# Ternary weight chunks turned by a transposing DMA, and quantised earlier

**Trace summary.** How to read it: one execution, slowest core, us unless ns; L and a number is a source line. 1 busy time by engine, 2 the same in 40 slices (tenths; PEclk the granted TensorE clock), 3 DMA queues, 4 the chain that set the end, 5 groups by cost and what they waited for, 6 DMA issues and landing times.

```text
span 1121.1 us, 20605 instructions
## 1 busy us (share of the span) xinstructions
PE 1044.5 (93%) x7884; PEld 731.6 (65%) x7884; DVE 665.2 (59%) x1207; ACT 478.0 (43%) x808; POOL 288.9 (26%) x153
## 2 busy tenths in 40 slices
PE   4899999999999999999999888888887999999998
PEld 3788888899988888899974333333333455545544
DVE  5444443543251455446369999999998765555551
ACT  3433333321123232321148666666666544444441
POOL 2100000000131101164244444444445522222220
PEclk9899999999999999999999999999999999999999
DMA  7010010142234111232142111111111323333321
GB/s 243 20 39 30 28 47 28 38 144 84 57 132 131 31 39 37 74 116 75 57 169 76 56 56 59 59 62 60 59 56 38 113 65 105 113 111 95 112 75 38
DMA packets 60319, 84.83 MB, mean 76 GB/s; under 512 B 3504, under 2 KB 48560, under 8 KB 60016
## 3 DMA queue, kind: packets, MB, share of 16 engines
q1 hardware_dynamic: 60272, 84.16, 23.7%
HBM read 71.31 MB, written 12.58 MB: 75 GB/s over the span
## 4 chain that ended last, share of the span: by engine, by line
PE 55%; issue 31%; POOL 8%; DVE 3%; ACT 1%; DMA 1%; POOLq 0%; SPq 0%; DVEq 0%; ACTq 0%
PE pj L891 17%; PE pj L709 17%; PE pj L530 12%; POOL acc L441 6%; PE tr L509 5%; PE sc L585 1%; PE sc L607 1%; POOL wpair L426 1%; POOL tern L454 1%; PE pj L842 1%; DMA ctxnat<-in_ctx 1%; DVE xt_lo L1228 1%; PE sc L517 1%; DVE stats L1257 0%; PE pj L786 0%
## 5 line engine op out<-in xcount | busy, mean ns | idle before, releaser
L891 PE MATMUL pj<-hsplit,ternT 128*128 128x512 f16 x1024 | 226.1, 379 | 0.0
L454 POOL TENSOR_TENSOR tern<-ratio,gscale 128x1024 bf16<-128x1024 bf16 x64 | 122.3, 1911 | 332.0 <-DVE ratio L1371 332.0
L709 PE MATMUL pj<-wpair,ot_hi 128*128 128x256 f32 x1024 | 187.3, 285 | 0.3 <-POOL wpair L426 0.2
L891 PEld LDWEIGHTS pj<-hsplit,ternT 128*128 128x128 bf16 x1024 | 99.5, 98 | 113.6
L709 PEld LDWEIGHTS pj<-wpair,ot_hi 128*128 128x128 f32 x1024 | 159.3, 192 | 1.4 <-POOL wpair L426 0.4
L530 PE MATMUL pj<-xt_hi,wpair 128*128 128x512 f32 x512 | 154.9, 405 | 1.9 <-DVE xt_lo L1228 1.9
L842 PE MATMUL pj<-xf_hi,ternT 128*128 128x512 f16 x512 | 154.3, 381 | 0.0
L842 PE MATMUL pj<-xf_lo,ternT 128*128 128x512 f16 x512 | 154.1, 380 | 0.0
L709 PE MATMUL pj<-wpair,ot_lo 128*128 128x256 f32 x512 | 144.8, 283 | 0.0
L1364 DVE TENSOR_REDUCE gsum<-wb 128x16 f32<-128x1024 bf16 x64 | 77.6, 1213 | 67.7 <-ACT wb L1046 67.4
L1134 ACT ACTIVATE ternT<-tr,up 128x128 bf16<-128x128 bf16 x256 | 69.7, 387 | 97.6 <-PE tr L509 97.6
(11 more groups left out here) (139 smaller groups left out, 1387.0 us busy)
## 6 DMA issues: line engine op xcount, KB each, us to landing
wf<-in_L_ffn_W_fc SPq DMA_DIRECT2D x32, 512.0 KB, 3.2
wf<-in_L_ffn_W_proj SPq DMA_DIRECT2D x32, 512.0 KB, 3.9
xs<-in_x SPq DMA_DIRECT2D x2, 2048.0 KB, 13.5
wnat<-in_L_xattn_Wq SPq DMA_DIRECT2D x8, 512.0 KB, 3.3
wnat<-in_L_xattn_Wout SPq DMA_DIRECT2D x8, 512.0 KB, 3.3
xs<-in_x SPq DMA_DIRECT2D x4, 1024.0 KB, 10.6
wnat<-in_L_attn_w_qkv SPq DMA_DIRECT2D x8, 512.0 KB, 4.1
residual_spill<-xs SPq DMA_DIRECT2D x1, 4096.0 KB, 12.3
```

The costliest lines, as they stand in the source:

```text
L454: nc.gpsimd.tensor_tensor(tern[u][:, :, :], ratio[:, :, :], gscale[u][:, :].unsqueeze(2).to_broadcast([P, GR, GROUP]), ALU.mult).then_inc( ...
L709: last = nc.tensor.matmul(part, ot[op][:, k, i * P:(i + 1) * P], wpair[pair % 2][:, :, wp, k, :], start=(k == 0 and op == wp and i % 2 == ...
L891: last = nc.tensor.matmul(pj[s][n][:, :], ternT[u][:, k, :], hsplit[:, blk, part, n * BANK:(n + 1) * BANK], start=(blk == 0 and part == 0) ...
```

**Old kernel.**

| | us |
|---|---|
| median of three runs | 1123.64 |
| the profiled execution | 1122.85 |
| its span in the trace | 1121.1 |
| TensorE busy | 1044.5 (93%) |
| VectorE busy | 665.2 (59%) |
| ScalarE busy | 478.0 (43%) |
| GpSimd busy | 288.9 (26%) |
| DMA, mean over the span | 76 GB/s |
| TensorE's mean granted clock | 0.993 |

**Task.**

```python
def _ternary_weight(w, group_size):
    wb = w.astype(jnp.bfloat16)
    wg = wb.reshape(-1, group_size)
    scale = jnp.clip(jnp.mean(jnp.abs(wg), axis=-1, keepdims=True), 1e-08, None)
    q = jnp.clip(jnp.round(wg / scale), -1.0, 1.0)
    qs = (q * scale).reshape(w.shape).astype(w.dtype)
    return w + jax.lax.stop_gradient(qs - w)
...
w1 = _ternary_weight(W_fc, GROUP)            # 4096 x 1024
h = jnp.einsum('bsd,hd->bsh', x, w1)
h = jnp.square(jax.nn.relu(h))
hn = _rms_norm(h)
w2 = _ternary_weight(W_proj, GROUP)          # 1024 x 4096
return jnp.einsum('bsh,dh->bsd', hn, w2)
...
x = x + _L0_xattn_ref(_layernorm(x), ctx_512, Wq, Wkv_expand, Wout)
x = x + _L0_attn_ref(_layernorm(x), w_qkv, b_qkv, w_fc, b_fc)
x = x + _L0_ffn_ref(_layernorm(x), W_fc, W_proj)
```

**Patch.** The transposes on TensorE and the copies behind them are gone. A scaled chunk is stored to DRAM (`tern_kept`) and read back by a transposing DMA into one of four buffers `ternT`; chunks of the second weight are then multiplied by `up2` on GpSimd, in place. Chunks 0 to 13 are quantised before the feed-forward part: 0 to 6 in the self-attention rounds, 7 to 12 in the output projection's steps, 13 after the last normalisation. In the hidden steps a chunk is made in three steps of four, and after them one in every step until 63 is made. The small operations on row powers run once for four chunks. The second weight's residual reload has two semaphores in turn, and `yT` has a place of its own. Loops over rounds become straight-line code on VectorE, GpSimd, ScalarE and the DMA issuer in part. In the self-attention rounds VectorE's order of `shift_scores` and `take_probs`, and of `scale_probs` and `out_low`, changes too.

```diff
+        tern_kept = nc.dram_tensor("ternary_kept", (CHUNKS, P, D), BF16, kind="Internal").ap()
+        READY = 14
+        RING = 4
+        PROJECTIONS = 4 * NB + 1
+        def made_in(step):
+            full = min(step, HB)
+            if step < HB and step % 4 == 3:
+                return None
+            return READY + full - full // 4 + (step - full)
...
+            def keep_ternary(c):
+                if c >= CHUNKS:
+                    return
+                sp.wait_ge(tern_ready, c + 1)
+                load_w(tern_kept[c], tern[c % 2][:, :, :].rearrange("p g w -> p (g w)"), tern_stored[c % 2])
+            def load_ternary(c):
+                if c >= CHUNKS:
+                    return
+                done = c - RING
+                if 0 <= done < HB:
+                    sp.wait_ge(proj_done, PROJECTIONS + done + 1)
+                elif done >= HB:
...
+                sp.wait_ge(tern_stored[c % 2], 16 * (c // 2 + 1))
+                sp.dma_start_transpose(ternT[c % RING][:, :, :], tern_kept[c]).then_inc(ternT_in[c % RING], 16)
...
+            sp.wait_ge(y_full, 2 * STEPS - 2)
+            for c in range(2):
+                load_ternary(c)
+            keep_ternary(READY - 2)
+            load_wf(READY + 1)
+            sp.wait_ge(bias_added, 4)
+            for c in range(2, RING):
+                load_ternary(c)
             sp.wait_ge(x_added, 2)
             sp.dma_start(spill, xd[:, :, :]).then_inc(x_spilled, 16)
...
+            def feed(c):
+                if c > 0:
+                    load_ternary(c + RING - 1)
+                made = made_in(c)
+                if made is not None:
+                    load_wf(made + 2)
+                    keep_ternary(made - 1)
...
+            def scale_hidden(c):
+                d, q = divmod(c - HB, Q)
+                part = ternT[c % RING][:, :, :]
+                pool.wait_ge(ternT_in[c % RING], 16 * (c // RING + 1))
+                nc.gpsimd.tensor_tensor(part, part, up2[:, q * KD:(q + 1) * KD].unsqueeze(2)
+                                        .to_broadcast([P, KD, P]), ALU.mult).then_inc(ternT_scaled, 1)
...
+            for c in range(CHUNKS - 2):
+                if 2 <= c < HB + 2:
+                    accumulate_square(c - 2)
+                if c + 2 >= HB:
+                    scale_hidden(c + 2)
+                made = made_in(c)
+                if made is not None and made < CHUNKS:
+                    scale_ternary(made, made % 2)
...
-            def ternary_transposes(c, u):
-
-                pe.wait_ge(tern_ready, c + 1)
-                transpose_group([ternflat[u][:, m * P:(m + 1) * P] for m in range(KD)], identb,
-                                lambda t: t[:, :].bitcast(BF16))
...
+            def hidden_product(c, halves, ks=range(KD)):
+                u = c % 2
+                pe.wait_ge(ternT_in[c % RING], 16 * (c // RING + 1))
...
-            def hidden_block(c, u):
-                wait_transposed()
-                ternary_transposes(c + 1, 1 - u)
+            def hidden_block(c):
                 wait_if(pe, h_relu, c - 1)
-                hidden_product(u, (0, 1))
+                hidden_product(c, (0, 1))
...
+            act.wait_ge(x_spilled, 32)
+            for c in range(HB):
+                if c > 0:
+                    high(c - 1)
+                made = made_in(c)
+                if made is not None:
+                    to_bf16(made + 1, (made + 1) % 2)
+                if c > 0:
+                    square(c - 1)
+                if c > 1:
                     act.wait_ge(h_low, c - 1)
-                take_hidden(c, u)
+                take_hidden(c, c % 2)
...
+                    if p == 1 and step < STEPS - 2:
+                        quantise(NB - 1 + step, (step + 1) % 2, True)
...
             def self_round(t, u, attend):
                 mask_scores(1, t - 1)
+                shift_scores(1, t - 1)
                 if attend:
                     take_probs()
-                shift_scores(1, t - 1)
+                scale_probs(1, t - 1)
                 if attend:
                     out_low(t - 2)
-                scale_probs(1, t - 1)
+                quantise(t - 1, 1 - u, True)
...
+            quantise(READY - 1, 1, True)
+            for c in range(HB):
+                if c > 0:
+                    low_hidden(c - 1, (c - 1) % 2)
+                made = made_in(c)
+                if made is not None:
+                    quantise(made, made % 2, made < HB)
+            low_hidden(HB - 1, 1)
```

More of the change, by code:

```diff
@@ L216, in perceiver_layer @@
         x_pair = [sem(f"x_pair{j}") for j in range(4)]
-        x_back, x_spilled = sem("x_back"), sem("x_spilled")
+        x_spilled = sem("x_spilled")
         kdup_in, out_done = sem("kdup_in"), sem("out_done")
         wf_in = [sem(f"wf_in{u}") for u in range(2)]
+        column_back = [sem(f"column_back{u}") for u in range(2)]
+        tern_stored = [sem(f"tern_stored{u}") for u in range(2)]
+        ternT_in = [sem(f"ternT_in{r}") for r in range(4)]
+        ternT_used, ternT_scaled = sem("ternT_used"), sem("ternT_scaled")
         tr_full = [sem(f"tr_full{b}") for b in range(2)]
@@ L332, in _, with load_wf @@
             sp.dma_start(bias_wide[:, :], bfc.partition_broadcast(P)).then_inc(bias_wide_in, 16)
-            for u in range(2):
-                load_w(wf[u][:, :], rows_of(w1, u), wf_in[u])
-            with sp.Fori(2, NB) as t:
-                sp.wait_ge(w_split, t + 1)
[L338 to L344, removed]
+            def load_wf(c):
+                if c >= CHUNKS:
+                    return
+                d, q = divmod(c - HB, Q)
+                wait_if(sp, wb_ready, c - 1)
+                load_w(wf[c % 2][:, :], rows_of(w1, c) if c < HB else w2[cols(d), q * D:(q + 1) * D], wf_in[c % 2])
@@ new lines, in load_w_block @@
+            def load_w_block(t):
+                sp.wait_ge(w_split, t + 1)
+                load_w(wnat[:, :, :], cols_of(wqkv, t) if t < NB else cols_of(wfc, t - NB), wnat_in)
+            for c in range(2):
+                load_wf(c)
+            for t in range(2, NB):
+                load_w_block(t)
+                load_wf(t)
+                if t > 2:
+                    keep_ternary(t - 3)
+            load_w_block(NB)
+            load_wf(NB)
+            keep_ternary(NB - 3)
+            load_w_block(NB + 1)
@@ L346, in _ @@
+            load_w_block(NB + 2)
             sp.wait_ge(q_ready, 2 * NB)
             sp.wait_ge(x_spilled, 16)
+            keep_ternary(NB - 2)
             for j in range(4):
                 back(xd, spill, j)
[L350 to L354, removed]
+                if j == 0:
+                    load_w_block(NB + 3)
+            load_wf(NB + 1)
@@ new lines, in _ @@
+            load_w_block(NB + 4)
+            load_wf(NB + 2)
+            for j in range(3):
+                keep_ternary(NB - 1 + j)
+                load_w_block(NB + 5 + j)
+                load_wf(NB + 3 + j)
+            keep_ternary(READY - 4)
+            load_wf(READY)
+            keep_ternary(READY - 3)
+            sp.wait_ge(y_full, 2 * STEPS - 2)
+            for c in range(2):
+                load_ternary(c)
+            keep_ternary(READY - 2)
+            load_wf(READY + 1)
+            sp.wait_ge(bias_added, 4)
@@ L366, in reload @@
             def reload(d):
-                sp.dma_start(x2[:, :, cols(d)], spill[:, :, cols(d)]).then_inc(x_back, 16)
-            for q in range(Q):
-                load_w2(0, q)
+                sp.dma_start(x2[:, :, cols(d)], spill[:, :, cols(d)]).then_inc(column_back[d % 2], 16)
+            for c in range(HB):
+                feed(c)
             sp.wait_ge(h_relu, HB)
@@ L374, in _ @@
             reload(0)
[L375 to L378, removed]
+            for d in range(NB):
                 for q in range(Q):
[L380 to L383, removed]
+                    feed(HB + d * Q + q)
+                if d > 1:
+                    sp.wait_ge(x_added, d + 1)
+                if d > 0:
+                    reload(d)
+                if d > 1:
+                    sp.dma_start(out_rows[:, :, cols(d - 2)], x2[:, :, cols(d - 2)]).then_inc(out_done, 16)
             sp.wait_ge(x_added, NB + 1)
@@ L467, in _ @@
             add_bias(2)
[L468 to L474, removed]
+            for b in range(4, NB):
+                scale_ternary(NB + b - 5, (b + 1) % 2)
+                split_out(b)
+                if b == 5:
+                    add_bias(3)
+            scale_ternary(READY - 3, 1)
+            scale_ternary(READY - 2, 0)
             pool.wait_ge(w_split, 2 * NB + 1)
             normalise(2, xd)
-            scale_ternary(2, 0)
+            scale_ternary(READY - 1, 1)
             pool.wait_ge(x_hi, 4 + 3 * 2 * TT)
             nc.gpsimd.memset(acc[:, :], 0.0).then_inc(acc_done, 1)
[L481 to L495, removed]
+            for c in range(CHUNKS - 2):
[6 more added lines that the diff above has]
```

(110 more changed lines are left out.)

62 lines of the change are left out of this document (34 added, 28 removed).

**Estimate beforehand.** VectorE was taken to bound the hidden stage and TensorE the second; savings of 67 and 17 us, less 6 given back, made 1123.6 - 84 + 6 = 1046 us, range 1026 to 1085.

**Outcome.** Change in run time: -4.2%.

The changed kernel takes 1077.53 us (median of four runs, 1075.76 to 1077.84) beside 1123.49 us before, a ratio of 0.9583 with a 95% interval of 0.9569 to 0.9597. The profiled execution took 1077.84 us, its span is 1076.1 us, 45.0 us less than before.

The account below looks back on a forecast made before the run.

Parts of the forecast that it names:

- The hidden stage becomes 32 x 7.1 = 227 us, 67 saved: First feed-forward half: with VectorE at 7.1 us a step, about TensorE's need, 294 us would become 227, 67 saved.
- the 5.3 us of quantising a chunk: Hidden stage: VectorE's quantising, 5.3 us of about 8.4 us a step, would run in three steps of four.
- The second stage becomes 32 x 7.07 = 226 us, 17 saved: Second feed-forward half: TensorE, without ternary transposes, would need 7.07 us a chunk, so 243 us becomes 226, 17 saved.
- Six microseconds given back ahead of the stages: Before the feed-forward products: 6 us lost to a denser VectorE queue in attention and first transposed chunks beside the 4 MB spill.
- The way to slower, transposing transfers of 10 us one after another: Feed-forward part: 64 serial transfers would need 640 us, not 537, ending near 1226 us; one chance in ten.

**Why the prediction was right in its direction and short on one term.**

The main cause of the measured 46 us is that VectorE, which set the pace of the hidden stage before, has less to do in each of its steps: that stage lost 43.8 us (294.5 to 250.7), the second lost 7.7, and the time ahead of them grew by 6.2. Undoing the parts one after another, in this order, priced the 43.8: 20.9 us is quantising that happens earlier or is spread (with it alone undone the hidden stage took 271.6 us and the kernel 1092.0), 11.3 us is that the small row-power operations run once for four chunks (undone as well: 282.9 and 1103.7), and 11.6 us is left for the path through DRAM and the transposing transfer with what else of the rewrite stayed in that kernel, six chunks quantised ahead instead of two among it. This last kernel's steady step took 9.17 us, 9.22 before: without transposes on TensorE and copies on ScalarE the step that VectorE paced was hardly shorter, and the 11.6 us lie at the two ends of the stage.

*The hidden stage becomes 32 x 7.1 = 227 us, 67 saved, from spreading the quantising and taking the transposes away.* This is the step that failed: 250.7 us were measured, 7.83 us a step. The work was not priced too low: TensorE needs 6.91 us a step, and VectorE was busy 194.2 us in the stage, 6.1 a step where 7.1 were forecast. What failed was to take the busier engine's work for the pace. In the changed kernel a chain of waits closes over two steps: ScalarE's hidden block, VectorE's low half and quantising, GpSimd's scaling and, behind it in GpSimd's program, the accumulation of squares, which frees the one `sq` buffer for ScalarE's next square; one turn in the trace took 16.9 us, the one before it 14.8, so about 7.9 us a step. Moving that accumulation one step earlier in GpSimd's program, with all work kept, brought the hidden stage to 227.2 us and the kernel to 1050.6 us. So the missing 23.5 us was an order on an engine that is busy half of the time there (128.3 of 250.7 us). TensorE's clock, 0.97 in the stage and 1.00 with the accumulation moved, follows the waits and is not shown to cost time: with idle transposes put on TensorE it was 0.99, and the stage took 250.9 us.

That the time still fell inside the range is partly luck. The sum had no term for sharing the row-power operations, which it counted in full in the 5.3 us of quantising a chunk, and their sharing gave 11.3 us of the 43.8. With the quantising late, running them for every chunk cost the kernel 11.7 us (1092.0 to 1103.7); if it cost as much on top of the whole change, which no run shows, that would have taken 1089 us, beyond the range's 1085.

*The second stage becomes 32 x 7.07 = 226 us, 17 saved.* In its steady part this held: a column of four chunks took 28.5 us (30.3 before), 7.12 a chunk. With eight idle transposes a chunk put back on TensorE the column was 30.3 us again, the stage 10.9 us longer and the hidden stage unchanged (250.9). The stage as a whole saved 7.7 us, because its first column took 38.1 us where it would have been 28.5. TensorE was through with that column after 34.2 us (834.75 to 868.94): it waited twice 2.2 us for GpSimd to scale a chunk, and 32 matmuls behind the second wait took 8.77 us, where 7.07 is usual, with the clock at 0.96 from 840 to 880 us. GpSimd was late because both scalings stood in its program behind the ternary scaling of a later chunk, which waited for VectorE (2.58 and 4.97 us); no transfer held it there. ScalarE then took the product 3.8 us late, of which the next column, 26.5 us, gave 2 back. With the accumulation moved TensorE was through after 29.6 us (809.30 to 838.87).

*Six microseconds given back ahead of the stages.* The reasons given were a denser VectorE queue in attention and the first transposed chunks beside the 4 MB spill. Right in size, 6.2 us, and half right in its reason: all of it goes with quantising early, since with that undone the feed-forward part began at 577.3 us, 0.5 us sooner than before. The transposed chunks beside the spill, which that kernel has too, showed no cost.

*The way to slower, transposing transfers of 10 us one after another.* It did not come. They landed 3.4 us after issue (3.0 to 5.3), one or two in a step of 7.8 us, and no wait of TensorE was put down to them; GpSimd, which scales the second weight's chunks as they land, waited 35.4 us for them in all, without holding up the steady columns. The Trainium skill's 1309 ns for one 128x128 block ("VectorE: DVE Perf Modes", section "The three transpose paths") is therefore no rate to multiply by eight blocks; the trace disagrees with that estimate of 10.5 us. The Trainium skill's 261 GB/s for transposing transfers ("DMA: Bandwidth & Descriptors", section "Latency and other measured facts"), an estimate of 1 us for 256 KB, is well under the 3.4 us measured; issue to landing is what a kernel has to cover.

The sum, term by term: 1123.6 - 84 + 6 = 1046 us forecast; 23.2 us less was saved in the hidden stage (43.8, not 67) and 9.3 less in the second (7.7, not 17), which gives the 1077.5 measured to within 1.2 us.

**What to carry to other kernels.**

When the busiest engine of a loop is relieved, the next limit need not be an engine: follow one block through all engines until it frees the buffer that the block after needs, add the durations, and divide by the steps that the turn spans. An operation that sits behind a long wait in an in-order engine carries that wait into whatever it releases, so place it by when its inputs come, not by where its loop index fits. Price a removed operation in each stage by itself: the same transposes were worth 11 us where TensorE bounds and nothing where it waits. Count small operations with what they wait for, not by their length alone: here one of 0.17 us took up to 2.2 us beside another engine's work.

**What the runs showed of the hardware.**

Several of VectorE's operations grew long when they started while GpSimd was at work: they ended just after GpSimd's operation, or a fixed time after it. In the timeline of the kernel with the accumulation moved:

```profile
654.60 1.90 POOL L520 TENSOR_TENSOR tern<-ratio,gscale 128x1024 bf16<-128x1024 bf16 x1 [4.96 <-DVE ratio L1405]
...
654.84 2.74 DVE L1514 TENSOR_TENSOR hsplit<-hq,hsplit 128x1024 f16<-128x1024 f32 x1
...
656.78 3.02 POOL L506 TENSOR_TENSOR acc<-acc,sq 128x1024 f32<-128x1024 f32 x1 [0.29 <-ACT sq L1206]
...
657.50 1.21 DVE L1398 TENSOR_REDUCE gsum<-wb 128x16 f32<-128x1024 bf16 x1
...
658.74 1.10 DVE L1399 TENSOR_SCALAR gscale<-gsum 128x16 bf16<-128x16 f32 x1
```

The low half, 1.23 us where it met no GpSimd operation (at 655.87 in the changed kernel), took 2.74 us here: it ended 1.08 us after the scaling did (656.50). A `gscale` on 16 values, 0.17 us alone, took 1.10 us and ended at 659.84, 0.04 after the accumulation. The reduction between them, 1.21 us, ran beside the accumulation unharmed, and the accumulation itself, 2.35 us when undisturbed, was stretched to 3.02 as it began while the low half ran. The Trainium skill says this in "SBUF — State Buffer", section "Who interferes with whom": VectorE's instructions with two inputs in SBUF contend with those of GpSimd that read SBUF, and in a two-port mode whichever began first keeps the shared ports for its whole instruction while the other waits; a reduction never contends on this chip. The trace agrees, with these numbers.

Size matters too. In the kernel with late quantising and the accumulation moved the shared `expo`, a `tensor_scalar` on 128x4 integers, ran from 692.28 to 693.96 us, to 0.02 after GpSimd's scaling, and `down` from 694.40 to 696.61, to 0.03 after its accumulation; all seven of each in the feed-forward part were held so. Before the change the same `expo` on 128x1, begun during the same scaling (703.69), took 0.15 us, as in every other step. So running the row-power operations once for four chunks saved less than their count says. By this account, which no run took apart, these waits are why three steps of that kernel took 7.78 us and every fourth 9.98, against the 7.1 to 7.6 us I had expected for VectorE: `gscale`, `expo` and `down` were longer than 0.17 us each by 1.6 us a step in the mean.
